# A layer tower on one core: own memory for the convolution, and its work one half block earlier

### What is the reference?

```python
h = tok_ref(x, emb_table, norm_weight, proj_weight)      # a table of 128 rows; h is a row of it
# attention stand-in
x_proj = einsum('btc,dc->btd', layernorm(h), w_in); xi, gate = split(x_proj, 2)
xc = causal depthwise conv of xi over 4 tokens + conv_b
h  = h + einsum('btd,cd->btc', silu(xc) * D * silu(gate), w_out)
# feed-forward
u  = einsum('bsd,fd->bsf', layernorm(h), W1)
q  = clip(round(u / 0.1), -32768, 32767)
h  = h + einsum('bsf,df->bsd', gelu(q * 0.1), W2)
```

### Which lines change?

The two halves of h no longer lie over `resid` and `h1`, but over the tanh buffer `th`, which gets two slots; the quantised pairs no longer have a buffer, but lie where the low half of the same pair will be written. The waits that kept `resid`, the halves and the quantised pairs apart go; tanh waits in their place for the turning of the tile two earlier. All queues of the convolution are moved: during mix(n) the engines now do tiles 2 and 3 of block n+1, during ffn_down(n-1) tiles 0 and 1 of block n+2. Before, it was tiles 0 and 1, and then 2 and 3, of block n+1. The arithmetic is the same. Without the table aliases, the last blocks and unchanged surroundings, and with empty lines left out:

```diff
-        th = sb("th", [P, DI], f32)
+        th = sb("th", [P, 2, DI], f32)
...
-        quant = sb("quant", [P, 2, 2, BT], i16)
...
+        hh = th[:, :, :].rearrange("p s c -> p (s c)").bitcast(f16).rearrange("p (s w c) -> p s w c", s=2, w=2)
...
+        def quant(p):
+            return a_t[:, 1, 2 * p:2 * p + 2, :].bitcast(i16)
...
-            for b in range(NB - 1):
+            for n in range(1, NB):
                 for t in range(TT):
-                    turn_xn(b + 1, t)
+                    if n + 1 < NB and t < TT - 1:
+                        turn_h(n + 1, t)
+                    turn_xn(n, t)
+                if n + 1 < NB:
+                    turn_h(n + 1, TT - 1)
                 for t in range(TT):
-                    if b + 2 < NB:
-                        turn_h(b + 2, t)
-                    store(b, t)
+                    store(n - 1, t)
...
-                elif n == 1:
-                    pool.wait_ge(h1_done, t + 1)
-                elif t % 2 == 0:
-                    pool.wait_ge(h_turned[TT // 2 + t // 2], 32 * (n + 1))
+                else:
+                    pool.wait_ge(h1_done, TT * (n - 1) + t + 1)
                 rows(resid[:, t, :], tok_rows, 0, TT * n + t, gathered[t])
...
+            def tile_follows(m, t):
+                g = TT * m + t + 1
+                gather_taps(g // TT, g % TT)
+                gather_gate(g // TT, g % TT)
+                h_lo(m, t)
+                gather_z((g + 1) // TT, (g + 1) % TT)
+            for t in range(1, TT):
+                tile_follows(1, t)
+            for t in range(2):
+                tile_follows(2, t)
             for m in range(2, NB):
                 n = m - 1
-                gather_taps(m, 1)
+                more = m + 1 < NB
+                gather_taps(m, 3)
                 layer_rstd(n, 0)
-                gather_gate(m, 1)
+                if more:
+                    gather_taps(m + 1, 0)
                 layer_rstd(n, 1)
+                gather_gate(m, 3)
+                h_lo(m, 2)
+                if more:
+                    gather_z(m + 1, 0)
                 layer_rstd(n, 2)
-                gather_taps(m, 2)
+                if more:
+                    gather_gate(m + 1, 0)
+                h_lo(m, 3)
+                if more:
+                    gather_z(m + 1, 1)
                 layer_rstd(n, 3)
-                h_lo(m, 0)
-                gather_z(m, 2)
-                h_lo(m, 1)
-                gather_z(m, 3)
-                gather_gate(m, 2)
-                gather_taps(m, 3)
-                h_lo(m, 2)
-                gather_gate(m, 3)
-                if m + 1 < NB:
-                    gather_z(m + 1, 0)
-                h_lo(m, 3)
-                if m + 1 < NB:
-                    gather_z(m + 1, 1)
-                    gather_taps(m + 1, 0)
-                    gather_gate(m + 1, 0)
                 for t in range(TT):
                     gather_residual(m, t)
+                if more:
+                    for t in range(2):
+                        tile_follows(m + 1, t)
             for t in range(TT):
                 layer_rstd(NB - 1, t)
...
-                if t >= 1 or not isinstance(m, int) or m >= 1:
-                    act.wait_ge(u_done, TT * m + t)
-                nc.scalar.activation(th[:, :], zbuf[:, t % 2, :], ACT.Tanh, scale=0.5).then_inc(tanh_done, 1)
+                if t >= 2:
+                    act.wait_ge(h_turned[t - 2], 32 * (m + 1))
+                elif not isinstance(m, int) or m >= 1:
+                    act.wait_ge(h_turned[t + 2], 32 * m)
+                nc.scalar.activation(th[:, t % 2, :], zbuf[:, t % 2, :], ACT.Tanh, scale=0.5).then_inc(tanh_done, 1)
             def h_hi(m, t):
                 act.wait_ge(h_done, TT * m + t + 1)
-                if t >= 2:
-                    act.wait_ge(h_turned[t - 2], 32 * (m + 1))
-                elif not isinstance(m, int):
-                    act.wait_ge(h1_done, TT * m)
-                elif m == 1:
-                    act.wait_ge(h_turned[t + 2], 32)
-                nc.scalar.activation(h_half(m, t, 0), zbuf[:, t % 2, :], ACT.Copy).then_inc(h_hi_done, 1)
+                nc.scalar.activation(hh[:, t % 2, 0, :], zbuf[:, t % 2, :], ACT.Copy).then_inc(h_hi_done, 1)
...
-                nc.scalar.activation(quant[:, p % 2, :, :], pf[p % 2][:, :, :], ACT.Copy,
+                nc.scalar.activation(quant(p), pf[p % 2][:, :, :], ACT.Copy,
                                      scale=QUANT / (S_XN * S_W)).then_inc(quant_done, 1)
...
+                if p % 2 == 1:
+                    g = TT + 1 + p // 2
+                    h_hi(g // TT, g % TT)
+                    tanh((g + 1) // TT, (g + 1) % TT)
+            h_hi(2, 1)
...
+            def conv_and_norm(n, tail, head):
+                m = n + 1
                 xn_hi(n, 0)
+                if tail:
+                    tanh(m, 2)
                 xn_hi(n, 1)
-                tanh(m, 1)
+                if tail:
+                    h_hi(m, 2)
+                    tanh(m, 3)
                 xn_hi(n, 2)
+                if tail:
+                    h_hi(m, 3)
                 xn_hi(n, 3)
-                h_hi(m, 0)
-                h_hi(m, 1)
-                for t in range(2, TT):
-                    tanh(m, t)
-                    h_hi(m, t)
+                if head:
+                    for t in range(2):
+                        tanh(m + 1, t)
+                        h_hi(m + 1, t)
...
+                g = TT + 1 + p // 2
+                if p % 2 == 0:
+                    silu(g // TT, g % TT)
+                    gate(g // TT, g % TT)
+                else:
+                    add_taps((g + 1) // TT, (g + 1) % TT)
+            silu(2, 1)
+            gate(2, 1)
...
+            def conv_and_norm(n, slot_b, slot_n, tail, head):
+                b, m = n - 1, n + 1
+                if tail:
+                    add_taps(m, 2)
                 layer_stats(n, slot_n, 0)
-                silu(m, 0)
-                gate(m, 0)
                 layer_norm(n, slot_n, 0)
+                if tail:
+                    add_taps(m, 3)
                 layer_stats(n, slot_n, 1)
+                if tail:
+                    silu(m, 2)
                 xn_lo(n, 0)
                 layer_norm(n, slot_n, 1)
-                add_taps(m, 1)
+                if tail:
+                    gate(m, 2)
                 layer_stats(n, slot_n, 2)
                 xn_lo(n, 1)
+                if tail:
+                    silu(m, 3)
                 layer_norm(n, slot_n, 2)
-                silu(m, 1)
-                gate(m, 1)
+                if tail:
+                    gate(m, 3)
                 layer_stats(n, slot_n, 3)
                 xn_lo(n, 2)
                 layer_norm(n, slot_n, 3)
                 xn_lo(n, 3)
-                finish(b, slot, 0)
-                add_taps(m, 2)
-                finish(b, slot, 1)
-                silu(m, 2)
-                gate(m, 2)
-                add_taps(m, 3)
-                finish(b, slot, 2)
-                silu(m, 3)
-                gate(m, 3)
-                finish(b, slot, 3)
+                finish(b, slot_b, 0)
+                if head:
+                    add_taps(m + 1, 0)
+                    silu(m + 1, 0)
+                    gate(m + 1, 0)
+                finish(b, slot_b, 1)
+                if head:
+                    add_taps(m + 1, 1)
+                finish(b, slot_b, 2)
+                if head:
+                    silu(m + 1, 1)
+                    gate(m + 1, 1)
+                finish(b, slot_b, 3)
```

More of the change, by code:

```diff
@@ L103, in lm_tower @@
         emb, nw_bc = out_sb[:, 0, :], out_sb[:, 1, :]
-        d_bc = quant[:, :, :, :].rearrange("p s k t -> p (s k t)").bitcast(f32).rearrange("p (s c) -> p s c", c=DM)
+        d_bc = resid[:, 2:4, :]
         cw_bc = h1[:, :, :].rearrange("p t c -> p (t c)").rearrange("p (j c) -> p j c", j=TAPS)
@@ L107, in lm_tower @@
         tap_stage = [zbuf[:, 0, :]] + [tapbuf[:, j, :] for j in range(TAPS - 1)]
-        zero_row = th[0:1, :]
+        zero_row = th[0:1, 0, :]
         tokn_t = resid[:, 0, :].rearrange("p (k v) -> p k v", k=KD)
@@ L191, in quad_part @@
             return w2t[:, part, 4 * g:4 * g + 4, :]
-        def h_half(m, t, part):
-            return (hh0 if isinstance(m, int) and m < 2 else hh)[:, t % 2, part, :]
+        def quant(p):
+            return a_t[:, 1, 2 * p:2 * p + 2, :].bitcast(i16)
         @block.sync
@@ L238, in turn_h @@
                     sp.wait_ge(part_done, TT * m + t + 1)
-                    sp.dma_start_transpose(out=h_t[:, s, :, t * P:(t + 1) * P], in_=h_half(m, t, s)).then_inc(h_turned[t], 16)
+                    sp.dma_start_transpose(out=h_t[:, s, :, t * P:(t + 1) * P], in_=hh[:, t % 2, s, :]).then_inc(h_turned[t], 16)
             def turn_xn(n, t):
@@ L340, in h_lo @@
                 pool.wait_ge(h_hi_done, TT * m + t + 1)
```

(90 more changed lines are left out.)

### What did one profiled run look like?

How to read it: one execution, slowest core, us unless ns; L and a number is a source line. 1 busy time by engine, 2 the same in 40 slices (tenths; PEclk the granted TensorE clock), 3 DMA queues, 4 the chain that set the end, 5 groups by cost and what they waited for, 6 DMA issues and landing times.

```text
span 1446.2 us, 15748 instructions
## 1 busy us (share of the span) xinstructions
PE 1275.2 (88%) x5682; PEld 565.7 (39%) x5682; DVE 804.3 (56%) x862; ACT 586.0 (41%) x615; POOL 685.2 (47%) x592
## 2 busy tenths in 40 slices
PE   6045896999999798999999899999979799999999
PEld 2012342444444343444444343444434344444444
DVE  2686654655646465564657565564647456465321
ACT  1362613517271442617162443627153261716142
POOL 1775664365555535554554635454543445463000
PEclk9567998999999999999999999999999999999999
DMA  8997789485766939585775949585794948575100
GB/s 325 376 348 196 212 199 198 145 229 169 202 202 156 239 113 239 170 222 167 200 235 137 264 123 236 176 219 167 188 231 99 220 160 224 167 191 157 37 22 30
DMA packets 269132, 274.38 MB, mean 190 GB/s; under 512 B 212404, under 2 KB 212532, under 8 KB 267063
## 3 DMA queue, kind: packets, MB, share of 16 engines
q0 software_dynamic: 51200, 184.57, 39.5%
q1 hardware_dynamic: 217910, 89.57, 27.8%
HBM read 204.08 MB, written 19.67 MB: 155 GB/s over the span
## 4 chain that ended last, share of the span: by engine, by line
PE 30%; POOL 18%; DMA 16%; DVE 16%; issue 8%; ACT 6%; DVEq 5%; ACTq 0%; SPq 0%
PE pf L784 23%; DMA gbuf<-gate_rows,ids 11%; DVE zbuf L591 7%; POOL resid L341 6%; PE py L798 4%; POOL tapbuf L298 4%; DVEq L613 4%; POOL rstd L347 3%; DVE zbuf L602 3%; POOL veps L345 2%; ACT quant L479 2%; DMA zbuf<-tap_rows,ids 2%; ACT resid L467 2%; DVE bn L614 2%; DVE zbuf L596 2%
## 5 line engine op out<-in xcount | busy, mean ns | idle before, releaser
L784 PE MATMUL pf<-xn_t,w1t 128*128 128x512 f16 x2048 | 460.1, 386 | 61.4 <-ACT quant L479 46.8
L798 PE MATMUL py<-w2t,a_t 128*128 128x512 f16 x2048 | 455.4, 384 | 35.5 <-DVE out_sb L638 35.5
L769 PE MATMUL pm<-wot,h_t 128*128 128x512 f16 x1536 | 342.7, 385 | 57.0 <-DMA h_t<-h 42.1
L591 DVE TENSOR_TENSOR zbuf<-zbuf,tapbuf 128x1024 f32<-128x1024 f32 x192 | 254.6, 1326 | 162.7 <-DMA zbuf<-tap_rows,ids 106.8
L298 POOL DMA_INDIRECT tapbuf<-tap_rows,ids x192 | 230.5, 1201 | 240.0 <-DVE zbuf L591 192.5
L784 PEld LDWEIGHTS pf<-xn_t,w1t 128*128 128x128 f16 x2048 | 202.0, 99 | 316.7 <-ACT quant L479 55.2
L798 PEld LDWEIGHTS py<-w2t,a_t 128*128 128x128 f16 x2048 | 201.3, 99 | 287.0 <-DVE out_sb L638 42.4
L632 DVE TENSOR_TENSOR a_t<-act,a_t 128x1024 f16<-128x1024 f32 x128 | 156.8, 1225 | 276.4 <-ACT act L488 276.4
L769 PEld LDWEIGHTS pm<-wot,h_t 128*128 128x128 f16 x1536 | 151.9, 99 | 245.7 <-issue 57.4
L456 ACT ACTIVATE th<-zbuf 128x1024 f32<-128x1024 f32 x64 | 67.6, 1057 | 387.8 <-DVE zbuf L591 387.8
L341 POOL TENSOR_TENSOR resid<-zbuf,resid 128x1024 f16<-128x1024 f32 x56 | 125.5, 2240 | 169.9 <-ACT resid L467 169.4
(11 more groups left out here) (64 smaller groups left out, 409.4 us busy)
## 6 DMA issues: line engine op xcount, KB each, us to landing
out_dram<-out_sb SPq DMA_DIRECT2D x64, 256.0 KB, 5.6
a_t<-in_L_ffn_W_dram SPq DMA_DIRECT2D x8, 1024.0 KB, 10.0
w2t<-in_L_attn_w_in_dram SPq DMA_DIRECT2D x4, 1024.0 KB, 14.9
tapbuf<-tap_rows,ids POOLq DMA_INDIRECT x192, 6.3
h<-in_L_attn_conv_w_dram SPq DMA_DIRECT2D x1, 2048.0 KB, 15.9
a_t<-in_L_attn_w_out_dram SPq DMA_DIRECT2D x2, 1024.0 KB, 23.3
xn_t<-act SPq DMA_TRANSPOSE x128, 3.5
h_t<-resid SPq DMA_TRANSPOSE x112, 3.5
```

The costliest lines, as they stand in the source:

```text
L591: nc.vector.tensor_tensor(zt, zt, tapbuf[:, j - 1, :], ALU.add).then_inc(tap_added, 1)
L769: mm = nc.tensor.matmul(pm[t % 2][:, :], h_t[:, s, k, t * P:(t + 1) * P], wot[:, w, k, :], start=(k == 0 and s == w), stop=(k == KI - 1 an ...
L784: mm = nc.tensor.matmul(pf[p % 2][:, j, :], w1t[:, w, k, cols], xn_t[:, s, k, :], start=(k == 0 and w == s), stop=(k == KD - 1 and (w, s) ...
L798: mm = nc.tensor.matmul(py[t % 2][:, :], a_t[:, s, k, tile], w2t[:, w, k, :], start=(k == 0 and s == w), stop=(k == KF - 1 and (s, w) == p ...
```

### What were the times without the change?

| what | value |
|---|---|
| time, median of 3 runs | 1463.53 us (1455.05 to 1471.25) |
| the profiled execution's own time | 1448.01 us |
| its span in the profile | 1446.2 us |
| mean granted TensorE clock | 0.953 of full speed |
| PE busy | 1275.2 us, 88% of the span |
| DVE busy | 804.3 us, 56% |
| POOL busy | 685.2 us, 47% |
| ACT busy | 586.0 us, 41% |
| mix / ffn_down / ffn_up matmuls on PE | 342.7 / 455.4 / 460.1 us |
| mean traffic of the DMA engines | 190 GB/s |

### What was predicted before the run?

TensorE was taken to bound the steady part; its 5.5 us of waits per block would become about 7, losing about 20 us over 13 full blocks, the last blocks giving a little back: 1480 us, range 1438 to 1512.

### Did it help?

Slower: a run takes 7.2% more time than it did.

The changed kernel took 1573.69 us (median of 4, 1560.33 to 1584.0) against 1467.39 us of the kernel before: a ratio of 1.0724, 95% interval 1.0591 to 1.0857. It is slower by 7%; the profiled execution took 1570.34 us (span 1568.5 us, mean granted clock 0.924 against 0.953). Some executions of the kernels here run a per cent or two longer at a lower granted clock; the ratios leave them out, the medians do not.

What follows compares the result with a forecast made beforehand.

Steps and rivals of the forecast that it cites:

- the 7 us of waits: TensorE's waits per block after the change, about 7 us against 5.5 us before, losing about 20 us over 13 full blocks.
- TensorE bounds the steady part and loses time to finish and quantise alone: Steady part before the change: TensorE waits 46.8 us for quantise and 35.5 us for finish, all the change can win.
- The wait in mix, 2.5 us: In each mix, the fourth tile waits about 2.5 us for tile 1's statistics, put behind tile 3's late tap adds.
- First finish at 40 us: First finish 40 us after mix starts, against 31.4 before; down's third tile wants it at about 37: 3 us more.
- VectorE's wait for tanh: Behind the statistics, VectorE waits for tanh and for reciprocal deviations that GpSimd issues late; no separate size given.
- The second finish's 1.5 us: In each block, the second finish adds another 1.5 us of wait, after the first finish's 3 us.
- Most of the quantise wait will go, some 3 us a block: Before up, freed memory readies the last tile a little earlier, removing most of the quantise wait, some 3 us a block.

### Why was the prediction right in direction and wrong in size?

The prediction was 1480 us with a range of 1438 to 1512; the time is 1573.69 us. Slower was forecast with a chance of 0.46 and is what happened, but by 106 us, not by 20. The direction is in part luck: a third of the 7 us of waits that the sum gave each block was the wait in mix, which turned out to cost next to nothing by itself.

**The main cause.** Two queue orders make the loss. The larger part comes from SyncE's queue: tanh of tile 3 now writes over the halves of tile 1, and the transposes that free them stand behind the transposes of the normalised tile 0, which waits for VectorE. VectorE stood idle for 5.5 us on that tanh in the block shown, and the first `finish` (VectorE's last step on a tile, which frees the bank that TensorE's down phase waits for) started 42.3 us after the start of mix instead of 31.4. With only that turning moved ahead, the kernel took 1510.16 us, 1.0449 of the kernel before instead of 1.0724; VectorE's waits for tanh fell from 90.6 to 22.5 us, TensorE's wait for finish from 76.7 to 22.9, and the 13 blocks of the middle, which had lost 96.3 us, were 62.3 us shorter. The second cause is an order on GpSimd: four gathers of residual rows ahead of the taps of the next tile, with 7.5 us of idle VectorE behind them; with only that order reversed the wait for quantise (ScalarE's emptying of the up phase's banks) fell from 48.9 to 10.4 us, the 13 blocks were 45.6 us shorter and the kernel took 1540.37 us. With both it took 1452.48 us, level with the 1459.22 us of the kernel before beside it (ratio 0.9973, 0.9922 to 1.0023).

**"TensorE bounds the steady part and loses time to finish and quantise alone" was right of the kernel before.** TensorE bounds the middle after the change too, and it is stopped by finish and quantise, to which the change adds the statistics in mix.

**"The wait in mix, 2.5 us" was right as a wait and wrong as a cost.** The sum had taps land late, so that the layer statistics, put behind their adds, held up the fourth tile of mix; that wait measured 1.7 us in the block shown. But with the statistics put ahead of the tap adds, mix ran through and the kernel took 1582.08 us, its 13 blocks only 7.2 us shorter: finish still started 42.3 us after the start of mix, so the time was waited for in down. Here the wait in mix was covered by a later, larger one on the same engine. With the two real causes gone, the tap adds' early place was even the better one: 1452.48 us with it, 1463.79 us without (0.9973 and 1.0164 of the kernel before).

**"First finish at 40 us" was near, its price was not.** 42.3 was measured. The sum took the third tile of down to want it at 37 and so charged 3 us; it wanted it at 36.6 (1144.8 - 1108.19), and the finish, begun at 42.3, let it start at 43.0: 6.4 us. The step that failed is the price of the late finish, 3 us against 6.4: VectorE's wait for tanh was named without a price, and the transpose that tanh waits for, and that itself waits for VectorE, was not named at all. Of the new waits that a piece of shared memory makes, each has to be followed to its queue's head. The second finish's 1.5 us showed, and smaller, only in kernels where the first came sooner (0.88 us in a block with the turning moved, 0.84 with both moves); here the late first covered it.

**"Most of the quantise wait will go, some 3 us a block" was wrong.** It stayed, 48.9 us against 46.8. This is the second step that failed. It took the last tile to be ready early because memory no longer held it; what held it was the gather of its taps, issued behind four gathers of residual rows and landing 11.9 us after issue (median in the block shown) instead of the span's median of 6.0.

**Two terms were missing.** The start-up is 26.0 us longer: in the first up phase the tanh of one tile after another stands ahead of quantise on ScalarE and waits 5.6 us for its tap adds, and mix(1) waits 18.9 us for statistics behind tap adds; this is read from the trace, and no run took it away (with both moves 19.2 us of it are left, mix(2) starting at 286.83 against 267.66, and the middle is 20.9 us shorter than in the kernel before, 1050.6 against 1071.5: the sum is level). And the sum had nothing for the clock: 31.9 us of the 96.3 lost in the middle are the same matmuls taking longer, at a mean granted clock of 0.95 instead of 0.98.

**The freed memory gave nothing that can be told from the noise.** The prediction counted on it for an earlier last tile. With the new memory alone, in the old order, the kernel took 1456.73 us beside 1459.22 us of the kernel before, a ratio of 0.9898 with an interval from 0.9768 to 1.0028.

### What carries over to other kernels?

When a buffer is given a second use, follow the new wait to the queue of what frees it, and look what stands ahead there: a transpose that could have gone about 11 us earlier (it was issued at 1129.66; mix had done with the tile that it writes over at about 1118.7, an estimate: 1108.19 and two thirds of 15.70 us) was held by an in-order queue whose head waited for the very engine that was waiting for the transpose. When work is moved between phases, all queues have to be ordered by when their work is needed first, the gathers too: the four gathers of residual rows, needed in the next block, stood ahead of taps needed at once. And a wait that one sees on the bottleneck engine can be worth next to nothing, as the one in mix was, where a later and larger wait covers it.

### What did the runs show of the hardware?

- A wait can be paid twice. In the block shown TensorE stood idle for 6.40 us; in the 3.80 us after it, 9 matmuls of 512 columns were done at a granted clock of 0.50, the lower of the two levels (1.2 GHz of 2.4), 422 ns each (3.80 / 9), where 32 of the next phase took 7.07 us, 221 ns each. In the kernel before, an idle time of 2.80 us was followed by 32 matmuls in 7.08 us, at the upper level. The length of the idle time alone does not tell: after 3.27 us in up, in the same block as the 6.40, 68 matmuls took 14.85 us (218 ns each), and after 3.48 us in an earlier block of the same kernel 96 took 23.68 (247 ns each):

```profile
634.13 23.68 PE L779 MATMUL pf<-xn_t,w1t 128*128 128x512 f16 x96 [3.48 <-ACT a_t L466]
```

  With waits of under 2 us in most places, the kernel with both moves was busy on TensorE for 1270.0 us, the changed one for 1307.9.
- VectorE and GpSimd got in each other's way where the new order put them side by side. The low half of a normalised tile (`xn_lo`, two inputs in SBUF) takes 0.66 us; beside GpSimd's `h_lo` (1131.80 to 1133.94) it ran from 1132.07 to 1134.50, 2.43 us, ending 0.56 us after it, about the time that it takes alone. Two of the four in the block shown took that long (2.43 and 2.45 us). The groups of that line in the kernel before and after (busy us, mean ns, idle before):

```profile
L627 DVE SCALAR_TENSOR_TENSOR act<-act 128x512 f16<-128x512 f32 x64 | 42.8, 668 | 10.7 <-ACT act L473 10.6
```

```profile
L618 DVE SCALAR_TENSOR_TENSOR act<-act 128x512 f16<-128x512 f32 x64 | 94.5, 1476 | 12.1 <-ACT act L462 12.1
```

  That is 51.7 us more of VectorE's time in the span. In the block shown it is hidden, behind the wait for tanh and behind the wait for the reciprocal deviation. It did not by itself make the loss: the kernel with both moves has it too and is level with the kernel before. What it costs there was not tried.

```profile
L624 DVE SCALAR_TENSOR_TENSOR act<-act 128x512 f16<-128x512 f32 x64 | 92.8, 1450 | 12.1 <-ACT act L468 12.1
```

  The Trainium skill states it as a rule (SBUF — State Buffer, section "SBUF: two separate sides"): a VectorE instruction with two SBUF inputs and a GpSimd instruction that reads SBUF share a port pair that is locked for a whole instruction, and the one that comes second blocks. This trace agrees, with 2.43 us against 0.66.
- Transposing DMAs of h landed in 5.2 us (median), up to 14.4, in the new order, where the order of before had them at 3.5. With both moves the median is 5.2 us too, so the slower landing did not by itself make the loss either.
